# A fused image pipeline: the order of operations on four engines is changed

## The diff under test

The bodies of the operations stay as they are, but for waits on ScalarE that the new order needs (`q_heads`, `k_copy`). The order in `step` changes on four engines, and some operations move to the round before or behind: on GpSimd the keys' normalisation comes at the end of the round, on ScalarE the token norm is applied a round later, and on VectorE the token offset moves to the start of the next round.

```diff
 # GpSimd
             def step(n, at):
-                if at(2):
-                    rotated(n - 2, 1)
-                if at(3):
-                    key_norm(n - 3)
-                    key_bias(n - 3)
-                if at(2):
-                    rotated(n - 2, 2)
                 if at(1, ROUNDS):
                     ln_root(n - 1)
                 if at(2):
+                    rotated(n - 2, 2)
                     key_centre(n - 2)
                 if at(0):
                     tok_root(n)
+                    tok_gain(n)
                 if at(2):
                     key_gain(n - 2)
                 if at(0):
-                    tok_gain(n)
                     tok_bias(n)
+                if at(2):
+                    key_norm(n - 2)
+                    key_bias(n - 2)
                 if at(1):
                     rotated(n - 1, 0)
+                    rotated(n - 1, 1)
...
 # ScalarE
             def q_heads(i, e):
+                act.wait_ge(s["q_turned"], i + 1)
+                if i > 0:
+                    act.wait_ge(s["scores_done"], TILES * i)
...
             def k_copy(i):
                 act.wait_ge(s["k_turned"], i + 1)
+                if i > 0:
+                    act.wait_ge(s["scores_done"], TILES * i)
...
             def step(n, at):
+                if at(3):
+                    v_copy(n - 3, 2)
+                if at(4):
+                    mix_copy(n - 4, 0)
+                if at(2):
+                    xin_copy(n - 2)
+                if at(1):
+                    tok_apply(n - 1)
+                if at(4):
+                    mix_copy(n - 4, 1)
                 if at(2):
                     v_copy(n - 2, 0)
+                if at(5):
+                    norm_out(n - 5)
...
                 if at(2):
                     key_square(n - 2)
-                    v_copy(n - 2, 2)
-                if at(1):
-                    xin_copy(n - 1)
-                if at(3):
-                    mix_copy(n - 3, 0)
-                if at(4):
-                    norm_out(n - 4)
-                if at(0):
-                    tok_apply(n)
...
 # TensorE: the end of the round
                 if at(3):
                     turn_k(n - 3)
                     states(n - 3)
+                if at(2):
+                    qkv(n - 2, 2)
+                if at(5):
+                    turn_normed(n - 5)
+                if at(3):
+                    scores(n - 3, 0)
+                if at(0):
+                    tokens(n)
                 if at(5):
                     gates(n - 5)
                 if at(3):
-                    scores(n - 3, 0)
+                    scores(n - 3, 1)
+                    mix_input(n - 3, 0)
+                if at(1):
+                    turn_xin(n - 1)
+                if at(3):
+                    mix(n - 3, 0)
...
 # VectorE
             def step(n, at):
+                if at(1):
+                    tok_offset(n - 1)
+                if at(3):
+                    newton(n - 3, 1, 6)
                 if at(2):
                     rotate(n - 2, 0)
                 if at(3):
-                    newton(n - 3, 2, 3)
+                    newton(n - 3, 6, 7)
                 if at(4):
                     residual(n - 4, 0)
-                if at(3):
-                    newton(n - 3, 3, 4)
-                if at(4):
                     mask(n - 4, 2)
                 if at(3):
-                    newton(n - 3, 4, 7)
+                    newton(n - 3, 7, 11)
+                if at(4):
+                    residual(n - 4, 1)
                 if at(2):
                     rotate(n - 2, 1)
-                if at(3):
-                    newton(n - 3, 7, 8)
-                if at(4):
-                    residual(n - 4, 1)
-                if at(3):
-                    newton(n - 3, 8, 11)
                 if at(1):
                     ln1_stats(n - 1)
+                    ln1_moments(n - 1)
                 if at(4):
                     residual(n - 4, 2)
-                if at(1):
-                    ln1_moments(n - 1)
-                if at(2):
-                    rotate(n - 2, 2)
-                if at(4):
                     ln2_stats(n - 4)
                     ln2_moments(n - 4)
                 if at(1, ROUNDS):
                     ln_eps(n - 1)
-                if at(2):
-                    key_sum(n - 2)
                 if at(3):
                     mask_state(n - 3)
                 if at(2):
-                    key_mean(n - 2)
+                    rotate(n - 2, 2)
+                if at(3):
+                    mask(n - 3, 0)
                 if at(1, ROUNDS):
                     ln_offset(n - 1)
+                if at(2):
+                    key_sum(n - 2)
+                    key_mean(n - 2)
+                if at(0):
+                    tok_stats(n)
                 if at(5):
                     take_logits(n - 5)
+                if at(0):
+                    tok_moments(n)
                 if at(3):
-                    mask(n - 3, 0)
-                if at(0):
-                    tok_stats(n)
-                    tok_moments(n)
-                if at(2):
-                    key_square_sum(n - 2)
+                    mask(n - 3, 1)
                 if at(0):
                     tok_eps(n)
                 if at(2):
+                    key_square_sum(n - 2)
                     key_eps(n - 2)
-                if at(3):
-                    mask(n - 3, 1)
-                if at(2):
                     newton(n - 2, 0, 1)
-                if at(0):
-                    tok_offset(n)
-                if at(2):
-                    newton(n - 2, 1, 2)
```

More of the change, by code:

```diff
@@ L674, in step @@
             def step(n, at):
+                if at(3):
[8 more added lines that the diff above has]
+                    mix_copy(n - 4, 1)
                 if at(2):
                     v_copy(n - 2, 0)
+                if at(5):
+                    norm_out(n - 5)
                 if at(4):
-                    mix_copy(n - 4, 1)
                     mix_copy(n - 4, 2)
@@ L682, in step @@
                 if at(3):
+                    q_heads(n - 3, 1)
+                    q_heads(n - 3, 0)
                     q_plain(n - 3)
[L684 to L687, removed]
                 if at(0):
@@ L693, in step @@
                     near_copies(n)
+                if at(5):
+                    normed_copy(n - 5)
                 if at(1):
@@ L927, in step @@
             def step(n, at):
-                if at(1):
-                    tokens(n - 1)
                 if at(4):
-                    mix_input(n - 4, 0)
-                    scores(n - 4, 1)
-                if at(2):
-                    turn_xin(n - 2)
-                if at(4):
-                    mix(n - 4, 0)
+                    scores(n - 4, 2)
+                    mix_input(n - 4, 1)
+                    turn_back(n - 4, 0)
                 if at(2):
@@ L939, in step @@
                 if at(4):
-                    mix_input(n - 4, 1)
-                    turn_back(n - 4, 0)
-                    scores(n - 4, 2)
                     mix(n - 4, 1)
@@ L945, in step @@
                     patches(n, 0)
+                if at(4):
+                    mix_input(n - 4, 2)
+                if at(0):
+                    patches(n, 1)
                 if at(2):
                     qkv(n - 2, 1)
+                if at(0):
+                    patches(n, 2)
                 if at(4):
-                    mix_input(n - 4, 2)
                     turn_back(n - 4, 1)
-                if at(0):
-                    patches(n, 1)
-                if at(4):
                     mix(n - 4, 2)
                 if at(0):
-                    patches(n, 2)
+                    patches(n, 3)
                 if at(3):
                     turn_q(n - 3)
+                if at(0):
+                    patches(n, 4)
                 if at(4):
                     turn_back(n - 4, 2)
-                if at(0):
-                    patches(n, 3)
-                if at(2):
[L964 to L968, removed]
                 if at(0):
```

## The computation

```python
h = tok(x)                         # patches of 16x16, four shifted projections, layer norm, gain, bias
h = concatenate([h, txt], axis=1)  # 16 x 324 x 128
h = h + attn(layernorm(h))
h = h + ffn(layernorm(h))

def attn(X):                       # 8 heads of 16
    q = xpos(X @ Wq)               # rotation with decay: x * cos + swap(x) * sin
    k = group_norm(xpos(X @ Wk))   # each head of each token: centre, divide, gain, bias
    v = X @ Wv
    q = q * sigmoid(q)
    out = ((q @ k.T) * decay) @ v  # causal
    return relu(out + X)

def ffn(x):
    expert = argmax(x @ gate_w.T)  # top 1 of 8, weight 1
    y = (silu(x @ w1[expert].T) * (x @ w3[expert].T)) @ w2[expert].T
    return y + gelu(x @ sw1.T) @ sw2.T
```

## Where the time went without the edit

| | us |
|---|---|
| median of 3 runs | 527.27 (527.17 to 529.63) |
| profiled execution, its own time | 526.45 |
| span of its trace | 524.6 |
| TensorE busy | 461.5 (88%) |
| VectorE busy | 293.5 (56%) |
| GpSimd busy | 294.9 (56%) |
| ScalarE busy | 239.4 (46%) |

### Profiler output for the unedited kernel

How to read it: one execution, slowest core, us unless ns; L and a number is a source line. 1 busy time by engine, 2 the same in 40 slices (tenths; PEclk the granted TensorE clock), 3 DMA queues, 4 the chain that set the end, 5 groups by cost and what they waited for, 6 DMA issues and landing times.

```text
span 524.6 us, 12721 instructions
## 1 busy us (share of the span) xinstructions
PE 461.5 (88%) x3876; PEld 378.8 (72%) x3877; DVE 293.5 (56%) x963; ACT 239.4 (46%) x580; POOL 294.9 (56%) x334
## 2 busy tenths in 40 slices
PE   3478889999999999997887789999999999999991
PEld 2445666666666666665564568888889999999991
DVE  0137999989999999998854361111133333333330
ACT  1335667766676667764431422343333333323320
POOL 4245556555665556566421017777447777776772
PEclk9666999999999999998866599999999999999997
DMA  8934222222212222001101107222466878877840
GB/s 301 288 82 192 88 62 76 74 61 75 57 48 63 75 76 75 24 19 29 30 16 32 38 4 256 83 81 74 104 200 216 267 241 288 274 254 251 253 149 0
DMA packets 47196, 63.96 MB, mean 122 GB/s; under 512 B 9860, under 2 KB 35654, under 8 KB 46896
## 3 DMA queue, kind: packets, MB, share of 16 engines
q1 hardware_dynamic: 42256, 53.68, 33.5%
q0 software_dynamic: 4608, 8.06, 4.8%
q10 hardware_dynamic: 288, 1.65, 0.8%
HBM read 46.77 MB, written 11.78 MB: 112 GB/s over the span
## 4 chain that ended last, share of the span: by engine, by line
PE 42%; DVE 4%; issue 2%; DMA 1%; POOL 1%; ACT 1%; POOLq 0%; SPq 0%; DVEq 0%; ACTq 0%
PE quad L1077 8%; PE bank L1005 8%; PE bank L1060 7%; PE quad L995 6%; PE bank L1067 4%; PE quad L1067 4%; POOL rstd L434 1%; DMA work<-base_rows,token_buf 1%; PE bank L887 1%; PE bank L1045 1%; PE quad L862 1%; DVE work L1172 1%; PE bank L876 1%; PE bank L882 0%; DMA base_rows<-rows 0%
## 5 line engine op out<-in xcount | busy, mean ns | idle before, releaser
L497 POOL DMA_INDIRECT sorted_rows<-rows,slot_of x48 | 46.6, 971 | 38.8 <-DVE slot_of L1428 24.5
L778 PE MATMUL bank<-x_sb,patch_w_sb 128*128 128x196 f32 x192 | 54.6, 387 | 9.8 <-DMA x_sb<-in_x 6.0
L521 POOL DMA_INDIRECT out<-work,token_buf x48 | 48.6, 1012 | 22.0 <-issue 16.1
L512 POOL DMA_INDIRECT work<-base_rows,token_buf x48 | 48.8, 1017 | 18.5 <-issue 11.6
L778 PEld LDWEIGHTS bank<-x_sb,patch_w_sb 128*128 128x128 f32 x192 | 37.3, 223 | 21.0 <-issue 10.2
L723 ACT ACTIVATE work<-quad 128x324 f32<-128x324 f32 x64 | 28.2, 441 | 52.3 <-PE quad L995 48.2
L1077 PE MATMUL quad<-w_sb,x_sb 128*128 x384 | 50.9, 276 | 1.2 <-DVE x_sb L1452 1.1
L1172 DVE TENSOR_TENSOR work<-quad,const_sb 98x784 f32<-98x784 f32 (+1 forms) x48 | 50.2, 1046 | 2.5 <-PE quad L862 2.5
L395 POOL TENSOR_TENSOR qk<-rot_a,rot_b 128x256 f32<-128x256 f32 x48 | 35.0, 729 | 28.5 <-DVE rot_b L1159 28.5
L1060 PE MATMUL bank<-row_t,w_sb 128*128 128x128 f32 x384 | 50.8, 275 | 0.0
L821 PE MATMUL bank<-qkv_w_sb,xin_t 128*128 128x384 f32 x96 | 45.6, 560 | 3.3 <-ACT xin_t L636 1.2
(11 more groups left out here) (125 smaller groups left out, 973.8 us busy)
## 6 DMA issues: line engine op xcount, KB each, us to landing
w_sb<-in_w SPq DMA_DIRECT2D x48, 512.0 KB
x_sb<-in_x SPq DMA_DIRECT2D x15, 588.0 KB, 4.0
sorted_rows<-pad_row SPq DMA_DIRECT2D x1, 3168.0 KB, 17.6
token_buf<-sorted_rows SPq DMA_DIRECT2D x48, 66.0 KB
rows<-token_buf SPq DMA_DIRECT2D x16, 192.0 KB, 2.4
w_sb<-in_w SPq DMA_DIRECT2D x1, 2048.0 KB, 8.5
normed_t_all<-normed_t SPq DMA_DIRECT2D x16, 98.0 KB, 2.1
base_rows<-rows SPq DMA_DIRECT2D x16, 98.0 KB
```

Source lines behind the costliest of these rows:

```text
L497: nc.gpsimd.indirect_dma_start(out=sorted_rows, out_offset=bass.IndirectOffsetOnAxis(ap=slot_of[0:WIDTH[t], j:j + 1].bitcast(U32), axis=0) ...
L512: nc.gpsimd.indirect_dma_start(out=base_c[:, off % 4, :], out_offset=None, in_=base_rows, in_offset=bass.IndirectOffsetOnAxis(ap=id_of(off ...
L521: nc.gpsimd.indirect_dma_start(out=out_rows, out_offset=bass.IndirectOffsetOnAxis(ap=id_of(off), axis=0), in_=fin_c[:, off % 4, :], in_off ...
L778: mm = nc.tensor.matmul(patch_ps, patch_w_sb[:, k, :], x_sb[:, i % 2, k, :], start=(k == 0), stop=(k == KC - 1))
```

## Measured

The kernel now needs 3.7% less time.

The changed kernel takes 509.55 us (median of 4 runs, 507.67 to 516.54), the kernel before 528.3 us (median of 4, 527.17 to 529.63). The ratio is 0.9632, 95% interval 0.9581 to 0.9683; runs in which the chip itself was disturbed are left out of it. The span of the trace falls from 524.6 to 506.7 us, by 17.9 us.

The account below looks back on a forecast made before the run. VectorE was taken to set the pace: 1.9 us of stretch and 0.58 us of wait made 2.5 us a round; two thirds, 1.6 us, over twelve rounds gave 19 us, so 508 us, 8 times in 10 between 499 and 519.

Parts of the forecast that it names:

- the first Newton operation: VectorE, image stage: L1131 takes 713 ns against 179 clean; moving it was to save 0.53 us a round.
- 1.6 us a round: Image stage, twelve full rounds: two thirds of the 2.5 us counted on VectorE's path, giving 19 us.
- The offset and its wait: VectorE's offset beside GpSimd's centring, after waiting for its power: 0.62 us of stretch and 0.58 us of wait a round.
- The squares and products: VectorE's Newton operations L1135 and L1137: three times 0.14 and three times 0.11 us to be saved a round.
- some Newton operations would still meet it: VectorE: some Newton operations still meet GpSimd's gain and bias products, one reason to take only two thirds; no separate size.
- TensorE is as full as VectorE: Image stage, 30 us stretch: TensorE busy 27.91 us, VectorE 27.81; a reason not to expect the whole 2.5 us.
- The expert stage stays as it is: The expert stage behind the image rounds was to keep its time; no gain counted there.
- The way to slower: Offset-to-projection chain 1 us late in each of twelve rounds, stretches only moving: 539 us; slower by over 0.5%: 0.09.

## Afterwards

### Why the time was right and the sum was not

The prediction was 508 us, between 499 and 519, and 509.55 us was measured. The direction and the mechanism were right. The sum behind the time was not: two of its terms missed, in opposite directions, and that the total came out near is luck.

**The main cause.** VectorE set the round of the image stage, and part of its time was spent held up by GpSimd's tensor operations and waiting for GpSimd's power. The new order takes 1.27 us a round from the offset and the wait ahead of it, and 0.51 us from the first Newton operation; 0.88 us of that is left in the round (14.76 to 13.88 us), 10.8 us over twelve rounds, out of 17.9 us in the span. It is shown from several sides. With the offset put back beside GpSimd's addition in the changed kernel, the round grew by 0.58 us as long as TensorE kept its full clock. With the first Newton operation moved under a longer GpSimd stretch in the kernel before, its time on VectorE (from its start to the next operation's start) and that of the operation ahead of it grew by 0.88 us together, and the round by the same 0.88. With two GpSimd operations, the gain and the centring of the keys, narrowed to 16 columns in the kernel before and every order kept, the round fell by 0.60 us.

**The step that failed: 1.6 us a round.** I counted 2.5 us a round and took two thirds of it, 1.6; measured was 0.9.
- The offset and its wait were sized right: 0.62 + 0.58 us forecast, 1.27 us measured. So was the first Newton operation: 0.53 us forecast, 0.51 measured.
- The squares and products were not. I had 0.75 us for both; the squares gave 0.31 us, and the products cost 0.35 us, because one of them landed beside GpSimd's gain and takes 0.76 us now. I had said that some Newton operations would still meet it, but not reckoned that one such meeting costs nearly half of the whole term.
- A term was missing. The old order put independent work between an operation and the one that reads its result; the new one often doesn't. Two such Newton operations in a row cost 0.22 us each where one followed by other work costs 0.09 or 0.10. Such gaps and one new wait of a mask for its scores make up most of the 0.92 us that the second Newton operation, the rotations and all other operations grew by.

**"TensorE is as full as VectorE" was right, and more exact than I put it.** In the kernel before, taking time from VectorE shortened the round, though with both narrowed GpSimd operations 0.27 us came back ahead of an operation that waits for TensorE. In the changed kernel it hardly shortens it: with the product that stands beside GpSimd's gain moved away from it, 0.47 us on VectorE, the round fell by 0.19 us, and with about 0.2 us taken out by exchanging two neighbours it did not fall at all; VectorE waited 0.17 us for a projection instead. From the last Newton operation over GpSimd's scale and bias to the third projection the other engines need the same 4.0 us as VectorE. So these runs found little more to gain on VectorE alone.

**The other miss: stretches that the sum left out.** Twelve rounds at 1.6 us were to give 19 us; they gave 10.8. The fill (all up to the third of the norms' offsets) gave 3.0 us, the drain (from the fifteenth offset to the shared expert) 3.3 and the rest 0.8, for which the sum had nothing; that these 7.1 us nearly made up for what the rounds fell short by is the luck. The fill belongs to VectorE's order: the variance of the second image's norm now stands ahead of the third rotation, which waits for a slow projection there, and comes at 34.84 instead of 36.95 us. With VectorE's old order put into the changed kernel the first round, from the first offset to the second, took 15.83 us, as before (15.85) and not 13.02. How the drain's 3.3 us divide between order and clock stays open: in the changed kernel's profile TensorE's granted clock fell there, and the two rounds behind the fifteenth offset took 15.53 and 16.23 us, while with two VectorE neighbours exchanged the same two rounds kept the full clock and took 13.88 and 13.06 us, and the whole drain 57.0 us instead of 59.7. The clock fell in the drain of the kernel before as well, to 0.50 from 246 to 251 us. "The expert stage stays as it is" held to 0.8 us.

**The way to slower did not come.** The chain of offset, normalisation, transpose, copy and projection was not late in the changed kernel: no wait stands ahead of VectorE's first rotation. It was a real danger, though. With the offset moved later in the kernel before, the normalisation on ScalarE came late, the keys' squares behind it too, and the round took 16.0 us.

### What to carry to other kernels

Count an operation's place, from its start to its engine's next start. The places of a round add up to the round, so they show where a gain went, waits and gaps included, which mean durations alone don't; a wait stands in the place of the operation ahead of it. When an engine's small operations are held beside another engine's long ones, freeing one can move what stands behind it under other long ones; so lay out the whole round of both engines, put independent work between an operation and its reader, and look which second way comes to light when the first gets shorter. Ask also what the new order does to the first and the last rounds: here they gave 6.3 us of the 17.9.

### What the runs showed of the hardware

- A Newton operation or an offset of VectorE that starts well inside a GpSimd product, sum or difference in SBUF ended in nearly all rounds 0.02 to 0.05 us after it, however small it is: the first Newton operation took 0.71 us beside the gain and 1.47 us beside power and gain, a product 0.76 us beside the gain, a step 0.99 us beside bias and addition, the offset 0.80 us beside the centring, for work that takes 0.15 to 0.18 us alone. It can stay held over two GpSimd operations that follow each other closely. Masks and rotations, which read PSUM, kept their 0.97 and 0.42 us, and three statistics that read one SBUF tile each kept their 0.67 us beside the keys' bias.
- The Trainium skill's page "SBUF — State Buffer", section "Who interferes with whom", has it that a VectorE instruction with two SBUF inputs contends with a GpSimd instruction that reads SBUF. The Trainium skill's page "SBUF — State Buffer", section "Summary: rules for kernel authors", adds that the second of the two to issue is blocked fully until the first finishes. For the offset and the products, which have two such inputs, the trace agrees, with the 0.02 to 0.05 us above.
- Operations with one SBUF input were held too: the first Newton operation took 0.71 us beside the gain, and the operation that adds epsilon to the keys' variance took 0.35 us where it started 0.54 us into the gain. GpSimd's powers did not hold them by themselves: the epsilon operation took 0.18 us where it started 0.41 us into the 0.71 us power over two columns, and the first Newton operation 0.20 us where it started 0.09 us into that power with a gain over 16 columns behind it. With the whole gain right behind the power it took 1.47 us; why the gain reaches back so far, the runs don't show. The Trainium skill's page "SBUF — State Buffer", section "Who interferes with whom", has it that of GpSimd and a VectorE instruction in a 2-port perf mode the one that issues first gets the shared port pair for the whole instruction and blocks the other. The runs don't show the mode; if these operations were in it, the powers differ from that, and the measurement decides.
- TensorE's granted clock can turn a small loss into a large one. With the offset put back into its collision, rounds of 14.46 us became 17.09 us once the granted clock fell inside them, to 0.50 in one stretch of 5 us; just ahead of it TensorE had been busy for 4.00 of 5 us. What made it fall there, and not in the kernel before with its longer round of 14.73 us, the runs don't show.
